# A two-directional state scan: the other half's end state as a faded sum, the backward scan item by item

## The diff under test

The other half's end state is no longer made by turning, scanning and keeping one column. A new table `fade` holds the decay to the power of four times the column's number, and is multiplied into the cosines and sines (`faded`); what enters is multiplied with it and summed in the same instruction (`sum_faded`), for three chunks early and for the last one when it is there. The own half's forward turn is split the same way. The forward scan stays whole; its states are made by item. The backward turn, scan and states are made by item, and so are their `enter` and `within` on TensorE. The second backward item's VectorE work now stands behind `statistics(0)`, and its `enter_own(1)` on TensorE behind `turn_in(0)`.

```diff
+            v.wait_ge(tab_step, 3)
+            for t in range(2):
+                last = vec.tensor_tensor(g.faded[:, t], g.fade[:], g.tab[:, BWD, t, 1:TAB], ALU.mult)
+            last.then_inc(g.summed_up, 1)
...
+            v.wait_ge(g.entered_early, 1)
+            v.wait_ge(g.summed_up, 1)
+            sum_faded(nc, g, 0, 0, CHUNKS - 1)
...
             for t in range(2):
-                enter_early(nc, g, 0, t, 0, CHUNKS - 1)
+                last = enter_part(nc, g, OTHER, t, 0, CHUNKS - 1)
+            last.then_inc(g.entered_early, 1)
+            for t in range(2):
+                enter_part(nc, g, OWN, t, 0, CHUNKS - 1)
+            enter_end(nc, g, OWN).then_inc(g.entered_early, 1)
+            turn_out(CHUNKS)
             pe.wait_ge(w_used, 5)
-            within(nc, g, FWD, 0, CHUNKS - 1)
-            enter_early(nc, g, 1, 0, 0, CHUNKS - 1)
-            turn_out(CHUNKS)
-            enter_early(nc, g, 1, 1, 0, CHUNKS - 1)
+            nc.tensor.matmul(of_chunks(g.bank[4][:], 0, CHUNKS - 1), g.KI[:, FWD, 0, :], of_chunks(own(g.u, OWN, 0), 0, CHUNKS - 1),
+                             start=True, stop=False, skip_group_check=True)
             pe.wait_ge(u_made, CHUNKS + 1)
-            for s in range(EARLY):
-                for t in range(2):
-                    enter_early(nc, g, s, t, CHUNKS - 1, CHUNKS)
-                enter_end(nc, g, s).then_inc(g.entered, 1)
-            within(nc, g, FWD, CHUNKS - 1, CHUNKS)
+            pe.wait_ge(g.summed_up, 2)
+            for t in range(2):
+                enter_part(nc, g, OTHER, t, CHUNKS - 1, CHUNKS)
+            enter_end(nc, g, OTHER).then_inc(g.entered, 1)
+            pe.wait_ge(g.summed_up, 3)
+            for t in range(2):
+                last = enter_part(nc, g, OWN, t, CHUNKS - 1, CHUNKS)
+            last.then_inc(g.entered, 1)
+            nc.tensor.matmul(of_chunks(g.bank[4][:], CHUNKS - 1, CHUNKS), g.KI[:, FWD, 0, :],
+                             of_chunks(own(g.u, OWN, 0), CHUNKS - 1, CHUNKS), start=False, stop=False, skip_group_check=True)
...
+            act.wait_ge(halves, 2)
+            nc.scalar.activation(g.fade[:], steps4[:, 0:OWN_Q], ACT.Exp, scale=S[:, 0, BWD:BWD + 1])
...
+def sum_faded(nc, g, late, first, end):
+    for t in range(2):
+        last = nc.vector.scalar_tensor_tensor(out=of_chunks(g.faded_product[:, t], first, end), in0=of_chunks(g.pV[OTHER][t][:], first, end),
+                                              scalar=-1.0 if t else 1.0, in1=of_chunks(g.faded[:, t], first, end),
+                                              op0=ALU.mult, op1=ALU.mult, accum_out=g.sums[:, late, t:t + 1])
+    last.then_inc(g.summed_up, 1)
...
-        def enter(s):
-            d, side, _, _ = SCANS[s]
-            pe.wait_ge(freed, s - 1)
+        def enter_own(i):
+            q = item_quads(i)
+            pe.wait_ge(freed, 1 + 2 * i)
             for t in range(2):
                 for r in range(2):
-                    last = nc.tensor.matmul(pV[s % 2][t][:], g.LV[:, t, 2 * d + r, :], own(g.u, side, r), start=(r == 0), stop=(r == 1))
-                last.then_inc(entered, 1)
+                    last = nc.tensor.matmul(pV[OTHER][t][:, q], g.LV[:, t, 2 * BWD + r, :], own(g.u, OWN, r)[:, q], start=(r == 0), stop=(r == 1))
+            last.then_inc(entered, 1)
...
-        def leave(s, q):
-            d = SCANS[s][0]
-            pe.wait_ge(stated, s + 1)
+        def within_backward(i):
+            q = item_quads(i)
+            for r in range(2):
+                out = pY[2 * BWD + r][:, q]
+                nc.tensor.matmul(out, g.KI[:, BWD, 0, :], own(g.u, OWN, r)[:, q], start=(i == 0), stop=False, skip_group_check=True)
+                if r == 0:
+                    nc.tensor.matmul(out, g.KI[:, BWD, 1, :], own(g.u, OWN, 1)[:, q], start=False, stop=False, skip_group_check=True)
+        def within_forward():
+            for n in range(2):
+                nc.tensor.matmul(pY[1][:], g.KI[:, FWD, n, :], own(g.u, OWN, 1 - n), start=(n == 0), stop=False, skip_group_check=True)
+        def leave(d, i):
+            q = item_quads(i)
+            pe.wait_ge(stated, STATES[d, i])
...
-        enter(2)
+        enter_own(0)
+        within_forward()
         pe.wait_ge(end_kept, 2)
-        within(nc, g, BWD, 0, CHUNKS)
-        leave(1, item_quads(0))
-        leave(2, item_quads(0))
+        within_backward(0)
+        leave(FWD, 0)
+        leave(BWD, 0)
         turn_in(0)
-        leave(1, item_quads(1))
-        leave(3, item_quads(1))
+        within_backward(1)
+        enter_own(1)
+        leave(FWD, 1)
+        leave(BWD, 1)
         leave_end()
         turn_in(1)
         keep_warm(12)
...
+        def rotate_forward(first, end):
+            part = lambda a: of_chunks(a, first, end)
+            r = rot[FWD]
+            if end == CHUNKS:
+                v.wait_ge(entered, 2)
+            else:
+                v.wait_ge(g.entered_early, 2)
+            for t in range(2):
+                last = vec.tensor_tensor(part(r[:, t]), part(pV[OWN][t][:]), part(g.tab[:, FWD, t, 0:CH]), ALU.mult)
+            if end == CHUNKS:
+                last.then_inc(freed, 1)
+                v.wait_ge(freed, 2)
+            else:
+                last.then_inc(g.summed_up, 1)
+                v.wait_ge(g.summed_up, 3)
+            vec.tensor_tensor(part(r[:, 0]), part(r[:, 0]), part(r[:, 1]), ALU.add).then_inc(turned, 1)
+        def state_other():
+            v.wait_ge(entered, 1)
+            sum_faded(nc, g, 1, CHUNKS - 1, CHUNKS)
+            v.wait_ge(g.summed_up, 4)
+            vec.tensor_reduce(z_other[:], g.sums[:].rearrange("p l t -> p (l t)"), AX.X, ALU.add).then_inc(freed, 1)
+            v.wait_ge(freed, 1)
+            cos, sin = (g.tab[:, BWD, t, 1:2] for t in range(2))
+            vec.tensor_tensor(Z[0][:, BWD, CH:CH + 1], z_other[:], cos, ALU.mult)
+            vec.scalar_tensor_tensor(out=Z[1][:, BWD, CH:CH + 1], in0=z_other[:], scalar=-1.0, in1=sin,
+                                     op0=ALU.mult, op1=ALU.mult).then_inc(stated, 1)
+        def scan_forward():
+            v.wait_ge(turned, 2)
+            vec.tensor_tensor_scan(z[FWD][:], decay(FWD).broadcast_to([128, CH]), rot[FWD][:, 0], 0.0, ALU.mult, ALU.add).then_inc(scanned, 1)
+        def in_scan_order(a, d, i):
+            return a[:, item_quads(i)] if d == FWD else a[:, item_quads(i)][:, ::-1]
+        def at_scan(d, i):
+            return item_quads(i) if d == FWD else item_quads(1 - i)
+        def states(d, i):
+            k = at_scan(d, i)
+            if d == FWD:
+                k = slice(max(0, k.start - 1), k.stop - 1)
+            for t in range(2):
+                to = after(Z[t], d)
+                last = vec.tensor_tensor(to[:, k] if d == FWD else in_scan_order(to, d, i), z[d][:, k], g.tab[:, d, t, k], ALU.mult)
+            last.then_inc(stated, 1)
+        def scan_backward(i):
+            k = at_scan(BWD, i)
+            r = rot[BWD][:, :, k]
+            v.wait_ge(entered, 3 + i)
+            for t in range(2):
+                last = vec.tensor_tensor(r[:, t], in_scan_order(pV[OTHER][t][:], BWD, i), g.tab[:, BWD, t, k], ALU.mult)
             last.then_inc(freed, 1)
+            v.wait_ge(freed, 3 + i)
+            vec.tensor_tensor(r[:, 0], r[:, 0], r[:, 1], ALU.add).then_inc(turned, 1)
+            v.wait_ge(turned, 3 + i)
+            initial = z_other[:] if i == 0 else z[BWD][:, k.start - 1:k.start]
+            vec.tensor_tensor_scan(z[BWD][:, k], decay(BWD).broadcast_to([128, ITEM_Q]), r[:, 0],
                                    initial, ALU.mult, ALU.add).then_inc(scanned, 1)
+            v.wait_ge(scanned, 2 + i)
...
-        rotate(0)
-        scan(0)
-        rotate(1)
-        for s in range(1, len(SCANS)):
-            scan(s)
-            if s + 1 < len(SCANS):
-                rotate(s + 1)
+        rotate_forward(0, CHUNKS - 1)
+        state_other()
+        rotate_forward(CHUNKS - 1, CHUNKS)
+        scan_forward()
+        v.wait_ge(scanned, 1)
+        states(FWD, 0)
+        scan_backward(0)
+        states(BWD, 0)
+        states(FWD, 1)
         vec.memset(gate[ITEMS - 1][:], 0.0)
         vec.memset(inverse[:, :, EX:], -float(EX)).then_inc(consts, 1)
         statistics(0)
+        scan_backward(1)
+        states(BWD, 1)
         scale(0)
         statistics(1)
```

More of the change, by code:

```diff
@@ L95, in __init__ @@
         self.bank = [ctx.enter_context(nc.psum_tensor(f"bank{n}", [128, CH], F32)) for n in range(8)]
-        self.pV = [self.bank[0:2], self.bank[2:4]]
+        self.pV = {OTHER: self.bank[0:2], OWN: self.bank[2:4]}
         self.h = sb("h", [128, CHUNKS, CH])
@@ L103, in __init__ @@
         self.LV = sb("LV", [128, 2, 4, 128])
+        self.fade = sb("fade", [128, OWN_Q])
+        self.faded = sb("faded", [128, 2, OWN_Q])
+        self.faded_product = sb("faded_product", [128, 2, OWN_Q])
+        self.sums = sb("sums", [128, 2, 2])
         self.carry = sb("carry", [F, 5, 128])
@@ L111, in __init__ @@
```

(33 more changed lines are left out.)

## The computation

```python
def binop(ei, ej):
    Ar_i, Ai_i, xr_i, xi_i = ei
    Ar_j, Ai_j, xr_j, xi_j = ej
    return (Ar_j * Ar_i - Ai_j * Ai_i, Ar_j * Ai_i + Ai_j * Ar_i, Ar_j * xr_i - Ai_j * xi_i + xr_j, Ar_j * xi_i + Ai_j * xr_i + xi_j)

def apply_ssm(Lbar_r, Lbar_i, B_bar_r, B_bar_i, C_real, C_imag, D, x):
    ...
    _, _, xs_r, xs_i = jax.lax.associative_scan(binop, (A_r, A_i, Bu_r, Bu_i), axis=1)
    ys = jnp.einsum('blp,hp->blh', xs_r, C_real) - jnp.einsum('blp,hp->blh', xs_i, C_imag)
    return ys + D * x
...
h = _L0_tok_ref(x, ...)
h = jnp.concatenate([jnp.broadcast_to(cls_tok, (h.shape[0], 1, h.shape[2])), h], axis=1)
h = h + _L0_attn_ref(_layernorm(h, axis=-1), ...)   # gelu(y_f) + flip(gelu(y_b))
h = h + _L0_ffn_ref(_layernorm(h, axis=-1), ...)    # gelu, softmax gate, expert of the largest
```

## Where the time went without the edit

| what | us |
|---|---|
| time, median of 3 runs | 136.69 (136.63 to 136.95) |
| the profiled execution's own time | 136.74 |
| its span, slowest core (spans of the 8 cores: 133.4 to 134.6) | 134.6 |
| PE busy | 118.5 (88%) |
| DVE busy | 93.1 (69%) |
| ACT busy | 59.1 (44%) |
| POOL busy | 62.8 (47%) |
| share of PE in the chain that ended last | 75% |

### Profiler output for the unedited kernel

How to read it: one execution, slowest core, us unless ns; L and a number is a source line. 1 busy time by engine, 2 the same in 40 slices (tenths; PEclk the granted TensorE clock), 3 DMA queues, 4 the chain that set the end, 5 groups by cost and what they waited for, 6 DMA issues and landing times.

```text
span 134.6 us, 1955 instructions; the slowest of 8 cores (133.4 to 134.6 us)
## 1 busy us (share of the span) xinstructions
PE 118.5 (88%) x636; PEld 85.5 (64%) x636; DVE 93.1 (69%) x248; ACT 59.1 (44%) x161; POOL 62.8 (47%) x115
## 2 busy tenths in 40 slices
PE   0258999999998997999999999997999999999850
PEld 0105887987976996568646978772665658746430
DVE  3876597787568627033999656557399978969983
ACT  3368856488593494410462441189655032000000
POOL 2748899979969768500000041600014261471470
PEclk9999999999999999999999999999999999999999
DMA  4995000000000000000000000000000001010101
GB/s 88 183 292 190 0 2 2 5 0 0 2 0 0 5 0 0 0 0 5 0 0 0 0 0 0 2 5 0 0 0 0 0 0 39 5 39 0 39 0 39
DMA packets 1531, 3.17 MB, mean 24 GB/s; under 512 B 178, under 2 KB 946, under 8 KB 1522
## 3 DMA queue, kind: packets, MB, share of 16 engines
q1 hardware_dynamic: 1522, 3.06, 8.2%
HBM read 2.53 MB, written 0.52 MB: 23 GB/s over the span
## 4 chain that ended last, share of the span: by engine, by line
PE 75%; ACT 8%; DVE 7%; DMA 3%; issue 2%; POOL 2%; SPq 0%; DVEq 0%; POOLq 0%
PE bank L1094 16%; PE bank L398 10%; PE bank L389 6%; PE bank L783 5%; PE bank L991 5%; DMA a_img<-in_image 3%; PE bank L380 3%; PE bank L1102 3%; PE bank L791 3%; PE bank L976 3%; PE bank L408 3%; PE bank L1042 3%; PE bank L1055 2%; PE bank L1019 2%; ACT b_hid L1179 2%
## 5 line engine op out<-in xcount | busy, mean ns | idle before, releaser
L324 DVE TENSOR_TENSOR a_prod<-bank,a_img 128x504 f32<-128x504 f32 (+1 forms) x36 | 23.6, 681 | 8.1 <-PE bank L389 8.0
L1094 PE MATMUL bank<-WdP,b_hid 128*128 128x512 f32 (+1 forms) x102 | 26.7, 406 | 0.0
L398 PE MATMUL bank<-consts,a_prod 128*128 128x128 f32 x144 | 21.9, 277 | 0.7 <-DVE a_prod L324 0.5
L398 PEld LDWEIGHTS bank<-consts,a_prod 128*128 128x128 f32 x144 | 18.2, 144 | 4.8 <-issue 2.3
L1094 PEld LDWEIGHTS bank<-WdP,b_hid 128*128 128x128 f32 (+1 forms) x102 | 17.6, 182 | 5.7 <-issue 1.1
L389 PE MATMUL bank<-a_ysb,a_conv 98*128 98x512 f32 x36 | 19.4, 549 | 2.0 <-DVE a_ysb L315 2.0
L1454 POOL TENSOR_SCALAR b_var<-b_mv 128x8 f32<-128x8 f32 (+1 forms) x3 | 1.0, 342 | 38.7 <-DVE b_mv L1286 38.7
L1365 DVE TENSOR_TENSOR b_ms<-bank,b_gate 128x512 f32<-128x512 f32 (+1 forms) x17 | 11.6, 682 | 1.9 <-PE bank L1094 1.4
L380 PE MATMUL bank<-a_img,small 128*96 128x512 f32 x8 | 5.9, 835 | 5.9 <-DMA a_img<-in_image 5.9
L962 POOL TENSOR_TENSOR b_quarter<-b_half 128x256 f32<-128x256 f32 (+1 forms) x8 | 5.9, 740 | 10.6 <-DVE b_half L1376 10.4
L389 PEld LDWEIGHTS bank<-a_ysb,a_conv 98*128 98x128 f32 x36 | 7.4, 209 | 4.0 <-issue 3.1
(11 more groups left out here) (218 smaller groups left out, 231.4 us busy)
## 6 DMA issues: line engine op xcount, KB each, us to landing
a_img<-in_image SPq DMA_DIRECT2D x1, 768.0 KB, 8.1
ffn<-in_ffn SPq DMA_DIRECT2D x1, 648.0 KB, 9.3
tokens<-b_res SPq DMA_DIRECT2D x4, 128.0 KB
a_img<-in_image SPq DMA_DIRECT2D x1, 320.0 KB, 4.6
a_ssm<-in_ssm SPq DMA_DIRECT2D x1, 320.0 KB, 8.4
consts<-in_consts SPq DMA_DIRECT2D x1, 196.0 KB, 4.9
bias<-in_bias SPq DMA_DIRECT2D x1, 128.0 KB, 9.7
small<-in_small SPq DMA_DIRECT2D x1, 90.5 KB, 2.6
```

Of the source, the lines that this page charges most:

```text
L324: vec.tensor_tensor(prod[:, k, :, lo:hi], pW[k % NW][:].rearrange("p (r w) -> p r w", w=HW)[:, :, lo:hi], there[:, :, lo + dw:hi + dw], AL ...
L398: last = nc.tensor.matmul(pS[:, 128 * j:128 * j + 128], prod[:, k, 2 * j:2 * j + 2, :], g.ident, is_transpose=True, start=(k == 0 and j == ...
L1094: last = nc.tensor.matmul(pE[n % NE][0:P], hid[i][value][:, h, t % 2, 128 * (t // 2):128 * (t // 2) + P], WdP[weight][:, h, :], start=(k = ...
```

## Forecast, written ahead of the run

The prediction took TensorE to bound the kernel where the change acts. A new wait of about 1.1 us and another 0.1 were added to 136.69 us, giving 137.9 us, range 136.9 to 138.6.

## On the chip

Run time went up by 1.2%.

The changed kernel took 138.76 us (median of 4 runs, 138.53 to 138.87), the kernel before, in the same rounds, 136.82 us (136.63 to 137.05). The ratio is 1.0121, with a 95% interval of 1.0098 to 1.0145: slower by 1.66 us (0.0121 x 136.82), between 1.3 and 2.0. The plain difference of the two medians, 1.94 us, lies in that interval too.

A forecast was written before the change was run, and what follows sets the result against it.

The forecast's parts named there:

- The cause: On TensorE: item 1's backward turn, scan and states can start only after its entering matmuls, so TensorE waits after forward leaving.
- The shorter VectorE chain gives nothing: Other half's end state: the shorter VectorE chain gains nothing by itself, since TensorE keeps the same number of columns.
- The size of the wait: TensorE after item 1's forward leaving: still from 78.5 to 79.6 us, about 1.1 us, while VectorE's 2.8 us of work ends.
- The wait where the last chunk comes: TensorE, where the last chunk comes: another 0.1 us of standing still.
- The strongest way to the other side: Leaving matmuls hid VectorE waits in their 3.58 and 3.46 us; TensorE now faster, time 136.3 us; chance of faster 0.12.
- The delay is passed on and item 0's lead is lost: Idle matmuls, fixed at 2.75 us, start at 83.6 instead of 82.40; later work follows, and item 0's gain is lost there.
- The work added early fits in idle time: Early part of the kernel: a table on ScalarE and two products on VectorE fit in idle time.
- The sum: Whole kernel: 136.69 + 1.2 = 137.9 us; chance of slower 0.76.

## Review

### Why the prediction was right in its cause and too low in its size

**The cause.** The change moved item 1's entering matmuls on TensorE from before the first leaving matmuls to behind the turning of item 0. Only the forward leaving matmuls, 1.73 us, are then left between them and the backward leaving matmuls, and the VectorE chain that must run between (turn, sum, scan, states) takes 2.8 us. TensorE, which bounds this stage, stood idle, 1.16 us by the profile's brackets, and every later instruction came later. The stretch from the first entering to the first idle matmul (the scan stage) grew from 28.84 to 30.43 us.

Four kernels show it, each the changed one in another order. With the entering matmuls put ahead of the turning of item 0, and item 1's backward scan ahead of the statistics of item 0, the stage took 29.00 us, TensorE had no idle time before the leaving matmuls, and the time was 0.9989 of the kernel before (0.9970 to 1.0008). With all within and entering matmuls put back ahead of the first leaving matmuls, and the same move on VectorE, it took 29.00 us and 0.9995 of the time. With the move on VectorE alone it stayed at 30.43 us, and 1.2% above the time before. With item 1's entering matmuls put just ahead of its within matmuls, and nothing else moved, it took 29.70 us, and there VectorE was held by the statistics of item 0. So about 1.43 of the 1.59 us are this wait. To lose it, the entering matmuls had to move first, and the statistics stood next in the way.

**The shorter VectorE chain gives nothing: right.** The prediction said that TensorE bounds the stage and does the same columns. The kernel with the faded sum kept and TensorE's work put back ahead of the first leaving matmuls took 0.9995 of the time before (0.9970 to 1.0021), and its stage was 0.16 us longer.

**The size of the wait: the step that was mis-sized.** It was put at 1.1 us, as 2.8 us of VectorE minus 1.73 us of leaving matmuls. It cost 1.42: in the changed kernel the two groups of leaving matmuls of item 1 took 82.40 - 77.43 = 4.97 us from their start to that of the next matmul, and 81.12 - 77.57 = 3.55 us where nothing waited, in the kernel with the entering matmuls ahead of the turning. The missing 0.3 us are handovers. VectorE began at 77.63, 0.20 after TensorE had gone on to the next matmul at 77.43, since the last entering one was still finishing (its recorded end is 77.59). TensorE began 0.06 us after VectorE's end. And the group behind the idle time took 1.92 us to the next start, against 3.55 - 1.73 = 1.82 in an unbroken stream; the record of its first matmul lasts 0.48 us, those of the others 0.38. That is 0.20 + 2.79 + 0.06 - 1.73 + 0.10 = 1.42. The Trainium skill, "TensorE: Matmul & The Clock Gate", section "Step-by-step: what each phase is for", says that the drain of one matmul overlaps the fill of the next in a stream, and that an isolated one can't hide it. By that rule, the trace agrees in kind: both ends of the wait lost what the stream had hidden.

**The wait where the last chunk comes: mis-sized too, by little.** It was put at 0.1 us, and no row was given for it. In the changed kernel the within matmuls ahead of it started at 60.41 and the next one at 61.28, when ScalarE's copy was done: 0.87 us for work of 0.65, so 0.22. Against it, a small wait of the kernel before went away: its leaving matmuls of item 0 took 3.58 us, those of the changed kernel 3.45. That leaves 0.09. The kernel with the faded sum and TensorE's work put back shows a net of 0.16 us (29.00 against 28.84); where the other 0.07 went was not traced.

**The strongest way to the other side** was that the leaving matmuls before hid waits for VectorE that would now be paid back. There was such a wait, of 0.13 us, in item 0's two groups; item 1's two groups took 3.55 us before and 3.55 where nothing waited. It was a tenth of the new wait.

**The delay is passed on and item 0's lead is lost: right.** The prediction let item 0 gain about 3 us and lose them behind the idle matmuls. It put item 0's leaving matmuls near 68.8 us, where its own terms give 68.7 (71.83 - 3.1); nothing hangs on that. Counted from the stage's start they began 2.7 us sooner (15.6 against 18.4), not 3.1. The normed item 0 and its turning by TensorE, in the kernel before:

```profile
81.90 0.69 DVE L1301 TENSOR_TENSOR b_xn<-b_hs,b_factor 128x512 f32<-128x512 f32 x1
```

```profile
84.99 0.60 PE L1027 MATMUL bank<-consts,b_xn 128*128 128x128 f32 x4
```

And in the changed one:

```profile
80.93 0.69 DVE L1368 TENSOR_TENSOR b_xn<-b_hs,b_factor 128x512 f32<-128x512 f32 x1
```

```profile
87.31 0.60 PE L1052 MATMUL bank<-consts,b_xn 128*128 128x128 f32 x4
```

In the changed kernel the norm was ready at 81.6 us, and TensorE turned it at 87.3, behind the idle matmuls; before, it was ready at 82.6 and turned at 85.0. So what the change won, a norm 1.7 us sooner when counted from the stage's start (27.6 against 29.3 us), met a fixed block of idle matmuls. The stages behind are equal to 0.1 us in both kernels. With six idle matmuls fewer, the wait still in place, the time was 0.9991 of the kernel before (0.9970 to 1.0012): the block stood on the path.

**The work added early fits in idle time: right.** From the first matmul to the first entering one took 47.2 to 48.1 us before and 47.2 to 47.8 after, and VectorE then had 1.25 us to spare before the first part of the faded sum.

**The sum.** 1.2 us were forecast and 1.66 measured (1.3 to 2.0), so the forecast lies just below the interval; the scan stage shows 1.59 us, the rest is within the interval. The range, 136.9 to 138.6, was set around 136.69 us for the kernel before, and there the measured ratio gives 138.3. The median itself, 138.76, is above the range's upper end.

### What to carry to other kernels

When two engines hand work back and forth, moving a producer later in the bounding engine's order is safe only while the work left between it and its consumer, on that engine, is longer than the other engine's chain plus the handovers, here 2.8 us and about 0.35. In this kernel a shorter chain on the engine that is not the bound was worth nothing in itself, and finishing one item sooner was worth nothing, since the bounding engine reached it behind a fixed block of other work. To find which of two placements binds, move each alone: the one that has idle time ahead of its consumer changes nothing. It can still bind once the other has moved, as the statistics did here.

### What the runs showed of the hardware that was not expected

The first of the two products for the faded tables took 2.26 us, the second 0.68, both 128x512 in SBUF. By VectorE's and GpSimd's timelines of the changed kernel:

```profile
52.50 2.86 DVE L365 TENSOR_TENSOR faded<-fade,tab 128x512 f32<-128x512 f32 x2
55.29 0.16 DVE L368 CAST WgP<-ffn 128x16 fp32r<-128x16 f32 x1
```

```profile
51.82 2.39 POOL L778 TENSOR_TENSOR WdP<-ffn,WdP 128x1024 fp32r<-128x1024 f32 x1
```

The first product ended at 54.76, 0.55 us after GpSimd's instruction (51.82 + 2.39 = 54.21), so it seems to have stood until GpSimd was through. A VectorE product that reads one of its tensors from PSUM (L337) ran beside the same GpSimd instruction from 51.90 us and took 0.69, as it did alone at 58.62. In the kernel before, the 128x16 cast took 1.71 us beside the same GpSimd instruction and ended 0.03 us after it; here, behind it, 0.16. VectorE's and GpSimd's timelines of the kernel before:

```profile
51.80 1.71 DVE L359 CAST WgP<-ffn 128x16 fp32r<-128x16 f32 x1
```

```profile
51.11 2.37 POOL L755 TENSOR_TENSOR WdP<-ffn,WdP 128x1024 fp32r<-128x1024 f32 x1
```

The Trainium skill, "SBUF — State Buffer", section "SBUF: two separate sides", describes the SBUF ports that VectorE and GpSimd share as an exclusive lock held for a whole instruction, by VectorE in a two-port mode, and also when it reads two tensors in SBUF while GpSimd reads there. By that rule, the trace agrees for the product; in which mode the cast ran, no run here shows. It cost nothing here, since VectorE had 1.25 us to spare before the first part of the faded sum.

The scan stage repeated itself to 0.02 us over the 8 cores of every kernel, while the times of 25 runs of the kernel before went from 136.45 to 137.82 us. A difference of 0.16 us, which the times can't show, can be read from such a stage.
